# DeepFM on one core: 127-partition gathers on GpSimd, the last partition's rows fetched by SyncE, in five of eight tiles

### What is the reference?

```python
lin = bias + x_num @ w_num + lin_cat[fid, x_cat].sum(axis=1)
vn = x_num[:, :, None] * v_num[None, :, :]
vc = v_cat[fid, x_cat]                                  # 1024 x 26 x 64, gathered
v = jnp.concatenate([vn, vc], axis=1)
sum_v = v.sum(axis=1)
interactions = 0.5 * (sum_v * sum_v - (v * v).sum(axis=1)).sum(axis=1, keepdims=True)
deep_in = jnp.concatenate([x_num, vc.reshape(vc.shape[0], -1)], axis=1)
h = jax.nn.relu(deep_in @ W1 + b1)                      # 1677 -> 1024
h = jax.nn.relu(h @ W2 + b2)                            # 1024 -> 512
h = jax.nn.relu(h @ W3 + b3)                            # 512 -> 256
return lin + interactions + h @ Wo + bo
```

### Which lines change?

In the tiles 2 to 6 the 26 gathers take partitions 0 to 126 (`SHORT = 127`). SyncE reads the 26 row numbers of partition 127 into registers, once GpSimd has opened the tile's gather, and issues 26 direct DMAs of one row each; they add to semaphores of their own, one to a group, for which TensorE waits too. Tiles 0, 1 and 7 are as before. The loops over tiles on SyncE, GpSimd and TensorE become unrolled code.

```diff
+SHORT = P - 1
+SHORT_TILES = range(2, TILES - 1)
...
+        last_row = [[sem(f"last_row{p}{g}") for g in range(GROUPS)] for p in range(2)]
...
-            with sp.Fori(0, (TILES - 2) // 2) as i:
-                for p in range(2):
-                    sp.wait_ge(xnum_ready, 2 * i + p + 1)
-                    load_xnum(2 * i + p + 2, p)
+            def load_last_row(t, p):
+                sp.wait_ge(gather_open, t + 1)
+                found = nc.values_load_multi_w_load_instructions(
+                    rows[p][SHORT:P, :], engines=[mybir.EngineType.SP], min_val=0, max_val=FIELDS * VOCAB - 1,
+                    skip_runtime_bounds_check_because="VectorE clamps the row numbers")[1]
+                for f, row in enumerate(found):
+                    sp.dma_start(emb[p][SHORT:P, f * ROW:(f + 1) * ROW],
+                                 table[bass.ds(row, 1), :]).then_inc(last_row[p][f // 4], 16)
+            for t in range(2, TILES):
+                sp.wait_ge(xnum_ready, t - 1)
+                load_xnum(t, t % 2)
+                if t in SHORT_TILES:
+                    load_last_row(t, t % 2)
...
-            def gather(t, p, last=False):
+            def gather(t, p, last=False, short=False):
                 pool.wait_ge(rows_ready, t + 1)
                 pool.sem_inc(gather_open, 1)
+                n_rows = SHORT if short else P
                 for f in range(FIELDS):
                     g, n = divmod(f, 4)
                     pool.indirect_dma_start(
-                        emb[p][:, f * ROW:(f + 1) * ROW], None, table,
-                        bass.IndirectOffsetOnAxis(ap=rows[p][:, f:f + 1], axis=0),
+                        emb[p][0:n_rows, f * ROW:(f + 1) * ROW], None, table,
+                        bass.IndirectOffsetOnAxis(ap=rows[p][0:n_rows, f:f + 1], axis=0),
                     ).then_inc(gathered_alone[n // 2] if last and g == SPLIT_GROUP else gathered[p][g], GATHERED)
...
-            with pool.Fori(0, (TILES - 4) // 2) as i:
-                for p in range(2):
-                    gather_over(2 * i + p + 2, p)
-            gather_over(TILES - 2, 0)
+            for t in SHORT_TILES:
+                gather_over(t, t % 2, short=True)
             gather_over(TILES - 1, 1, last=True)
...
+                if t in SHORT_TILES:
+                    pe.wait_ge(last_row[p][g], 16 * len(BLOCKS[g]) * 2 * (t // 2))
...
-            with pe.Fori(0, (TILES - 2) // 2) as i:
-                tile(2 * i + 1, 1, i + 1)
-                tile(2 * i + 2, 0, i + 2)
+            for t in range(1, TILES - 1):
+                tile(t, t % 2, t // 2 + 1)
```

More of the change, by code:

```diff
@@ L267, in _, with gather_over @@
             gather(1, 1)
-            def gather_over(t, p, last=False):
+            def gather_over(t, p, last=False, short=False):
                 pool.wait_ge(x_turned, group_no(t - 1, 0))
@@ L272, in gather_over @@
                 pool.wait_ge(sq_done, t - 1)
-                gather(t, p, last)
-            with pool.Fori(0, (TILES - 4) // 2) as i:
-                for p in range(2):
-                    gather_over(2 * i + p + 2, p)
-            gather_over(TILES - 2, 0)
+                gather(t, p, last, short)
+            for t in SHORT_TILES:
+                gather_over(t, t % 2, short=True)
             gather_over(TILES - 1, 1, last=True)
```

### Where does the old version spend its time?

How to read it: one execution, slowest core, us unless ns; L and a number is a source line. 1 busy time by engine, 2 the same in 40 slices (tenths; PEclk the granted TensorE clock), 3 DMA queues, 4 the chain that set the end, 5 groups by cost and what they waited for, 6 DMA issues and landing times. The chain is left out here.

```text
span 283.6 us, 3423 instructions
## 1 busy us (share of the span) xinstructions
PE 242.0 (85%) x1168; PEld 190.8 (67%) x1168; DVE 123.6 (44%) x306; ACT 73.3 (26%) x128; POOL 200.0 (71%) x215
## 2 busy tenths in 40 slices
PE   0349888989899879979799879989799979998996
PEld 0237546767788658857687658858588858876785
DVE  1957666538422624125332525126231434325653
ACT  3545554222121213022121313013030402113151
POOL 4777777777777777777777777777777777777400
PEclk9987999999999999999999999999899999999999
DMA  6779888363234333333234332333333332333200
GB/s 214 210 248 254 239 251 233 27 110 29 32 27 28 28 29 34 26 26 28 33 27 27 26 27 34 26 27 27 26 27 27 26 28 26 26 29 27 21 0 3
DMA packets 11881, 18.38 MB, mean 65 GB/s; under 512 B 4096, under 2 KB 5504, under 8 KB 11872
## 3 DMA queue, kind: packets, MB, share of 16 engines
q0 software_dynamic: 6656, 6.94, 29.1%
q1 hardware_dynamic: 5216, 11.33, 12.0%
HBM read 18.25 MB, written 0.00 MB: 64 GB/s over the span
## 5 line engine op out<-in xcount | busy, mean ns | idle before, releaser
L260 POOL DMA_INDIRECT emb<-in_table,rows x208 | 199.0, 957 | 65.7 <-issue 61.6
L310 PE MATMUL acc<-w_hi,x_hi 128*128 128x512 f32 x208 | 88.7, 426 | 0.0
L310 PE MATMUL acc<-w_lo,x_hi 128*128 128x512 f32 x208 | 83.4, 401 | 0.0
L318 PE MATMUL acc<-w_hi,x_lo 128*128 128x512 f32 x208 | 67.2, 403 | 1.7 <-DVE x_lo L694 1.7
L694 DVE TENSOR_TENSOR x_lo<-xT,x_hi 128x256 fp32r<-128x256 f32 (+1 forms) x57 | 22.7, 399 | 93.4 <-ACT x_hi L553 93.4
L553 ACT ACTIVATE x_hi<-xT 128x256 fp32r<-128x256 f32 (+1 forms) x57 | 20.8, 365 | 151.9 <-PE xT L292 151.6
L292 PE MATMUL xT<-ident,emb 128*128 128x128 f32 x104 | 23.0, 296 | 36.6 <-DMA emb<-in_table,rows 36.1
L318 PEld LDWEIGHTS acc<-w_hi,x_lo 128*128 128x128 f32 x208 | 39.5, 192 | 12.4 <-DVE x_lo L694 3.8
L310 PEld LDWEIGHTS acc<-w_hi,x_hi 128*128 128x128 f32 x208 | 40.6, 195 | 8.9 <-ACT x_hi L553 1.6
L292 PEld LDWEIGHTS xT<-ident,emb 128*128 128x128 f32 x104 | 12.6, 145 | 50.2 <-DMA emb<-in_table,rows 36.1
L310 PEld LDWEIGHTS acc<-w_lo,x_hi 128*128 128x128 f32 x208 | 40.5, 195 | 6.2
(11 more groups left out here) (92 smaller groups left out, 176.2 us busy)
## 6 DMA issues: line engine op xcount, KB each, us to landing
raw<-in_W SPq DMA_DIRECT2D x18, 512.0 KB, 4.7
emb<-in_table,rows POOLq DMA_INDIRECT x208, 3.3
emb<-in_w_num SPq DMA_DIRECT2D x1, 504.8 KB, 4.1
raw<-in_v_num SPq DMA_DIRECT2D x1, 416.0 KB, 3.5
xnum<-in_x_num SPq DMA_DIRECT2D x8, 48.0 KB, 2.9
vectors_all<-in_vectors SPq DMA_DIRECT2D x1, 384.0 KB, 6.0
cat<-in_x_cat SPq DMA_DIRECT2D x1, 104.0 KB, 2.0
raw<-in_x_num_rows SPq DMA_DIRECT2D x1, 52.0 KB, 4.7
```

What stands on the lines that cost most here:

```text
L260: pool.indirect_dma_start(emb[p][:, f * ROW:(f + 1) * ROW], None, table, bass.IndirectOffsetOnAxis(ap=rows[p][:, f:f + 1], axis=0),).then_ ...
L310: pe.matmul(acc[p][h][:, :], x_hi[slot(p, g)][:, n * P:(n + 1) * P], w[:, k, h * BANK:(h + 1) * BANK], start=False, stop=False)
L318: mm = pe.matmul(acc[p][h][:, :], x_lo[slot(p, g)][:, n * P:(n + 1) * P], w1_hi[:, k, h * BANK:(h + 1) * BANK], start=False, stop=k == KB - 1)
```

### How long did it take before?

| what | value |
|---|---|
| time, median of 3 (lowest to highest) | 286.32 us (285.69 to 286.39) |
| the profiled execution: its own time, its span | 285.81 us, 283.6 us |
| mean granted TensorE clock | 0.982 |
| TensorE matmul busy | 242.0 us, 85% |
| GpSimd busy | 200.0 us, 71% |
| VectorE busy, ScalarE busy | 123.6 us, 73.3 us |
| gathers (L260) | 208, mean 957 ns busy, 65.7 us idle before them in total |
| gathers, issue to landing | 3.3 us median |
| DMA moved | 18.38 MB |

### Faster or slower?

The edit cost 72.5% of the run time.

| | before | after |
|---|---|---|
| time, median | 286.0 us (285.44 to 286.39) | 493.43 us (493.03 to 493.66) |
| ratio after / before | | 1.725, 95% interval 1.722 to 1.729 |
| span of the profiled execution | 283.6 us | 491.2 us |
| mean granted TensorE clock | 0.982 | 0.812 |

The account below looks back on a forecast made before the run. The prediction took GpSimd's gather rhythm to bound tiles 2 to 6; a period of 31.0 us, limited by the buffer, saves 1.5 us a tile, 7.5 us over five: 286.3 - 7.5 = 279 us, range 267 to 292.

Parts of the forecast that it names:

- GpSimd's rhythm sets the pace of these tiles: Tiles 2 to 6: a gather starts every 1.25 us without a gap, so 26 fields take 32.5 us and bound the tile.
- 127 rows all go to one engine: Gathers of tiles 2 to 6: 127 divides by nothing from 2 to 16, so one engine gets all its rows.
- GpSimd fills one list instead of sixteen: Gathers of tiles 2 to 6: guessed to shorten each by 0.15 us, to a rhythm of 1.10 us.
- The rival in the prediction: Tiles 2 to 6: gather costs GpSimd the same, lands on one engine; period 33.3 us, about 290 us; slower given 0.4.
- The landing of 9.2 us: Gathers of 127 rows in tiles 2 to 6: land after about 9.2 us, not 3.3 us.
- The estimate of 50 ns a row: GpSimd's gather queue: 50 ns a row from its engine-time share; 127 rows in a line take 6.3 us, not 0.4 us.
- the slack of 5.4 us: Gathers waiting for the previous tile's sum: 5.4 us from that sum to their start, against a landing 5.9 us later.
- The prediction's path over the buffer: Tiles 2 to 6: 15 gathers, 9.2 us landing, 5.0 us to the sum, 0.3 us issue make a 31.0 us period.
- SyncE's row DMAs fit beside it: Tiles 2 to 6: SyncE's 26 row DMAs a tile fit beside the new period of 31.0 us.

### Why was the prediction wrong?

**The cause of the outcome.** A gather of 127 rows costs GpSimd 2.54 us, one of 128 rows 0.945 us. With 0.30 us of issue behind each, a tile's 26 gathers went from 32.5 us to 74 us, GpSimd ran without a gap, and 130 x 1.595 us = 207.4 us is the loss. With the short gathers put alone into the kernel before, it took 493.2 us, ratio 1.725; with all the rest of the change, its row DMAs sent to a buffer aside, and gathers of 128 rows it took 285.8 us, ratio 1.0003 (0.9991 to 1.0014). The time is GpSimd's own work: the first such gather ended at 74.13 us, and its first packet moved at 74.81 us.

**That GpSimd's rhythm sets the pace of these tiles: right.** Its gathers follow one another with nothing but 0.30 us of issue before and after the change, and the end moved by what they grew.

**That 127 rows all go to one engine: borne out, as far as packets and times can show it.** The trace does not name the engine of a packet. It has 8 packets of 15 or 16 rows for the 127 rows, where 128 rows had 16 packets of 8, and where 126 rows had 14 packets of 9 rows. Ten other counts that 16 does not divide fit the same rule: with k the largest divisor of the count up to 16, a gather takes 0.863 us + 0.0132 us x (rows / k); rows / k is the length of a list, the rows of one engine. The line was drawn through 113 and 127 rows (k = 1) and then forecast 125, 122, 121, 119 and 106 rows (k = 5, 2, 11, 7, 2) within 0.01 us of the median measured. Counts that 16 divides lie up to 0.03 us below it (112 rows 0.925 us). The Trainium skill, "DMA: Bandwidth & Descriptors", section on why a DMA increments its semaphore by 16, gives this choice of k; by that rule 127 has one engine, and every count tried here agrees.

**That GpSimd fills one list instead of sixteen, which shortens a gather by 0.15 us: wrong, and this step failed.** The gather grew by 1.595 us. The guess had no row behind it and the sign was the other way. I took GpSimd's cost to be one charge for each engine served; the runs show one charge for each row of the longest list, 0.0132 us, whatever the number of lists: 63 rows in 9 lists of 7 take 0.95 us, 64 rows in 16 lists of 4 0.90 us, 124 rows in 4 lists of 31 1.28 us. Nor is it one list: with 127 rows, fifteen packets of four bytes a row go out beside each packet of rows, and the same four bytes a row stand in for rows at every other count below 16 lists (126 rows: 2 packets of 36 bytes beside 14 of 9 rows). It looks as if GpSimd wrote an entry for all sixteen engines at each row of the longest list, so that one list of 127 is sixteen lists of 127; no run took these entries away, so that reading stays an inference. The Trainium skill, "DMA: Bandwidth & Descriptors", section on the anatomy of one DMA, calls descriptor generation small and variable; here a gather occupied GpSimd for up to 2.54 us, and the measurement decides.

**The rival in the prediction** let the gather cost the same and land later, 290 us. It had the same blind spot: neither case let GpSimd's own work grow, so the range to 292 us left out what happened. The bound was within reach: if 128 rows in lists of 8 take 0.945 us and nothing tells how much of it goes with list length, the case that all of it does has to be priced as well.

**The landing of 9.2 us: too long, and without effect.** It was 5.8 us. The estimate of 50 ns a row, 6.3 us for 127 rows, was taken from the queue's share of engine time. That share is no duration of the rows: 127 rows of 52 bytes showed 45.4%, 127 rows of 260 bytes 33.1%, and they landed at 5.4 and 5.8 us. With the short gathers alone in the kernel before, the eight packets of a gather's 127 rows took 1.8 us in the median, 14 ns a row, and a gather's first packet started 0.68 to 0.70 us behind the end of GpSimd's work on it. So of the 2.5 us by which the landing grew, 1.6 us are GpSimd's longer work, and 0.9 us lie behind it (3.3 us from the end of the work to the landing, against 2.35 us for 128 rows). With the gathers 2.84 us apart GpSimd waited for no buffer: nothing but about 0.30 us of issue stands before a gather, and the slack of 5.4 us never came into play. The prediction's path over the buffer would, as an estimate with the measured sizes, be 15 x 2.84 + 5.8 + 5.0 + 0.3 = 53.7 us a tile, far below the 74 us of the 26 gathers.

**That SyncE's row DMAs fit beside it: right.** 26 of them take SyncE 11.7 us of a 74 us tile, and with them and gathers of 128 rows the time did not move.

**What did not cause it.** TensorE's granted clock averaged 0.75 of 2.4 GHz, a mix of its two levels, between 80 and 440 us, where it stood at 0.99 in 80 to 230 us before; it came down when TensorE began to stand idle for rows (161.8 us of waits for the gathers in that stretch), and the costliest matmuls of layer 1 went from 426 to 497 ns on average over the span. The added time of GpSimd alone fills the difference, so nothing is left for the clock to explain. Busy time (and count) of TensorE, its weight loads, VectorE, ScalarE and GpSimd, then the clock, the DMA share and GB/s, in those stretches, after, then before:

```profile
80.00:440.00 360.00, 198.71 (x681) 153.85 (x681) 58.91 (x116) 30.39 (x61) 321.27 (x128) 0.75 0.33 15
```

```profile
80.00:230.00 150.00, 136.61 (x666) 109.15 (x665) 53.03 (x115) 29.70 (x60) 113.42 (x121) 0.99 0.35 28
```

### What carries over to other kernels?

Where GpSimd's gathers set the pace, give each a row count with a large divisor up to 16: here 126 or 120 rows cost 0.97 to 0.98 us, 128 0.945 us, 124 1.28 us, 122 1.66 us, 127 2.54 us. The longest list (rows over that divisor) sets the cost, and even 32 rows take 0.86 us, so few, full gathers are the cheap form. And when a prediction's sum hangs on a number that no row shows, price both signs of it: one gather's time in the trace splits in more than one way. A kernel that gives each tile its own row count reads several points of such a rule in one run.

### What did the runs show of the hardware that was not expected?

- An indirect gather's work on GpSimd is 0.863 us + 0.0132 us for each row of the longest list; bytes do not enter it (52 or 260 bytes a row, 2.54 us both).
- A list of rows of 260 bytes is sent in rounds of up to 16 rows, one of 52 bytes in rounds of up to 64. Each round has 16 packets, and those without rows carry four bytes for each row of the round: 144 packets for 127 and for 113 rows of 260 bytes, 80 for 122, 48 for 124, 32 for 128 or 63, and 48 for 127 rows of 52 bytes.
- The packets of a gather move after GpSimd's work on it: in all 130 gathers of 127 rows, put alone into the kernel before, the first packet started 0.68 to 0.70 us behind the end of that work.
- 127 rows on what the packets say is one engine land in 5.8 us from the start of the gather, only 0.9 us later behind its end than 128 rows over sixteen.
- 130 single-row DMAs with addresses from registers cost SyncE about 0.45 us each and the kernel nothing.
